# Layer 0's first two steps fed by 0/1 matmuls on chip, transposes in even steps, and a new order of GpSimd's work

**Profiler page.** The page is one execution under the profiler, slowest core; times in us unless marked ns, Lnnn a source line. Parts: engine busy times, 40 slices in busy tenths (PEclk is TensorE's granted clock), DMA queues, the critical chain, the costliest instruction groups (busy, mean ns, idle before and its releaser), DMA issues.

```text
span 1295.4 us, 13894 instructions
## 1 busy us (share of the span) xinstructions
PE 1140.9 (88%) x5008; PEld 363.1 (28%) x5008; DVE 1109.1 (86%) x505; ACT 840.0 (65%) x877; POOL 918.3 (71%) x582
## 2 busy tenths in 40 slices
PE   0029876999999999999999999999999999999998
PEld 0002221323233233323332323232332333223243
DVE  0018885999999999999999999999999999999800
ACT  0018754777777677767777777767777777677442
POOL 7746888688888788888888888887888884444200
PEclk9978987999999999999999999999999999999999
DMA  2462516444444354545454444434444545333100
GB/s 49 113 224 46 179 52 194 164 162 148 150 146 151 116 177 151 186 153 185 153 180 156 165 160 162 166 115 151 145 152 148 187 150 183 148 132 106 40 7 0
DMA packets 86254, 179.77 MB, mean 139 GB/s; under 512 B 17990, under 2 KB 64838, under 8 KB 69786
## 3 DMA queue, kind: packets, MB, share of 16 engines
q1 hardware_dynamic: 69484, 173.82, 37.3%
q0 software_dynamic: 16384, 4.23, 4.1%
q10 hardware_dynamic: 318, 0.85, 0.2%
HBM read 159.43 MB, written 19.41 MB: 138 GB/s over the span
## 4 chain that ended last, share of the span: by engine, by line
DVE 42%; issue 21%; DMA 20%; PE 9%; POOL 4%; SPq 3%; ACT 2%; ACTq 0%; DVEq 0%
DVE slot L395 40%; DMA rep_b<-rows_dram 16%; PE acc L455 4%; POOL emb L332 3%; DMA x_sb<-rows_dram 2%; SPq L206 1%; DVE z L412 1%; PE s_ps L534 1%; POOL pool_prod L353 1%; DMA rep_a<-rows_dram 1%; DVE z L405 1%; DMA rows_dram<-x0t 1%; SPq L224 1%; SPq L233 1%; PE tr L534 1%
## 5 line engine op out<-in xcount | busy, mean ns | idle before, releaser
L455 PE MATMUL acc<-slot,w_sb 128*64 128x512 f32 x3840 | 873.5, 600 | 47.1 <-DVE slot L395 46.3
L332 POOL DMA_INDIRECT emb<-in_tbl,ids_sb x512 | 485.7, 949 | 152.9 <-issue 148.9
L455 PEld LDWEIGHTS acc<-slot,w_sb 128*64 128x64 f32 x3840 | 262.4, 137 | 641.2 <-issue 440.5
L353 POOL TENSOR_TENSOR pool_prod<-s_sb,rep_b 128x4096 f32<-128x4096 f32 x32 | 286.9, 8965 | 122.7 <-PE acc L455 104.1
L395 DVE TENSOR_TENSOR slot<-x_ps,rep_b 128x2048 f32<-128x2048 f32 x128 | 286.7, 2280 | 13.6 <-issue 13.3
L395 DVE TENSOR_TENSOR slot<-x_ps,rep_a 128x2048 f32<-128x2048 f32 x128 | 286.6, 2280 | 6.3 <-ACT x_ps L608 6.3
L599 ACT ACTIVATE s_sb<-x_sb 32x1024 f32<-32x1024 f32 x256 | 270.2, 1055 | 4.1
L395 DVE TENSOR_TENSOR slot<-s_ps,rep_a 128x2048 f32<-128x2048 f32 x98 | 220.7, 2280 | 31.1 <-ACT s_ps L563 25.6
L395 DVE TENSOR_TENSOR slot<-tr,rep_a 128x2048 f32<-128x2048 f32 x62 | 139.0, 2280 | 67.5 <-ACT tr L563 60.2
L455 PE MATMUL acc<-pool_prod,w_sb 128*64 128x512 f32 x768 | 180.0, 604 | 14.1 <-POOL pool_prod L353 14.1
L587 ACT ACTIVATE x_sb<-acc 64x512 f32<-64x512 f32 x256 | 151.6, 592 | 41.8 <-PE acc L455 38.8
(11 more groups left out here) (42 smaller groups left out, 218.3 us busy)
## 6 DMA issues: line engine op xcount, KB each, us to landing
rep_a<-rows_dram SPq DMA_DIRECT2D x64, 1024.0 KB, 8.0
rep_b<-rows_dram SPq DMA_DIRECT2D x64, 1024.0 KB, 6.6
rows_dram<-x0t SPq DMA_DIRECT2D x128, 128.0 KB
emb<-in_tbl,ids_sb POOLq DMA_INDIRECT x512
partner<-rows_dram SPq DMA_DIRECT2D x60, 96.0 KB
partner<-rows_dram SPq DMA_DIRECT2D x30, 128.0 KB
partner<-rows_dram SPq DMA_DIRECT2D x60, 64.0 KB
partner<-rows_dram SPq DMA_DIRECT2D x66, 32.0 KB
```

Of the source, the lines that this page charges most:

```text
L332: nc.gpsimd.indirect_dma_start(emb[i % 2][:, m, :], None, tables[m][:, :], bass.IndirectOffsetOnAxis(ap=ids_sb[:, i % IDS, m:m + 1], axis= ...
L353: nc.gpsimd.tensor_tensor(pool_prod[layer][:, :, :, :], s_sb[layer][:, :, :].unsqueeze(2).broadcast_to([P, 2, n, CH]), rep_tiles(s, t, n), ...
L455: last = nc.tensor.matmul(bank[H * c:H * c + H, :], weight, moving[:, c, :], start=start, stop=stop)
```

**Timings so far.**

- time, median of 3 runs: 1295.27 us (1295.0 to 1295.48)
- profiled execution: time, span: 1297.09 us, 1295.4 us
- TensorE busy (matmul): 1140.9 us, 88%
- VectorE busy: 1109.1 us, 86%
- GpSimd busy: 918.3 us, 71%
- ScalarE busy: 840.0 us, 65%
- VectorE slot product, 128x2048: 2280 ns
- GpSimd indirect DMA (32 for a tile): 949 ns, x512
- GpSimd products, 128x4096 and 128x2048: 8965 and 4590 ns
- ScalarE copy to tr, and of x0t: 1101 and 1018 ns
- HBM read, written: 159.43 MB, 19.41 MB

**Computes.**

```python
e = jnp.stack([tbl_0[ids[:, 0]], ..., tbl_31[ids[:, 31]]], axis=1)      # 2048 x 32 x 16
x0 = xk = e
for W in (W0, W1, W2):             # 32x32x64, 32x64x64, 32x64x64
    xk = relu(einsum('bmd,bhd,mhk->bkd', x0, xk, W))
    outs.append(sum(xk, axis=2))
h = concatenate([concatenate(outs, axis=1), dense_ctx], axis=1)        # 2048 x 208
h = maximum(h @ W_top1 + b_top1, 0)
h = maximum(h @ W_top2 + b_top2, 0)
y = h @ W_top3
```

**Change tried.** In step 0 the partner rows and the four `rep_a` windows, and in step 1 the partner rows, no longer come through DRAM: the gathered tile is transposed once more, with the 32 fields on the partitions (`turn_fields`), ScalarE keeps that in SBUF, and matmuls with slices of a 0/1 matrix (`picks`, built by VectorE from the identity) put each pattern row in its place (`pick`, `keep_tile`). `rep_b` of step 0, and the windows of step 1, still come from DRAM; step 1's rows are stored ahead of step 0's. Of the second tile GpSimd gathers 22 fields, then makes its first product, then gathers the other ten; in each step its layer 1 product of s+1 comes before its layer 2 product of s, and half a tile is gathered one step sooner. The transposes of tiles 1 and 2 stand in layer 1 of steps 1 and 3, those of tiles 3 to 15 in layer 2 of the even steps 4 to 28; on SyncE's queue a turned tile's stores, windows and partner rows now follow each other directly (`turned_rows`). ScalarE's order in a step is moved to fit.

```diff
-EARLY_TURN = {0: (1, 5), 2: (2, 0)}
-LATE_TURN = {s: ((s + 3) // 2, 5) for s in range(3, STEPS - 4, 2)}
+TURN_IN_FIRST = {1: (1, 2), 3: (2, 2)}
+TURN_IN_SECOND = {s: (s // 2 + 1, 4) for s in range(4, STEPS - 2, 2)}
...
-    return 1 + sum(at < s for at in (*EARLY_TURN, *LATE_TURN))
+    return 1 + sum(at <= s for at in TURN_IN_FIRST) + sum(at < s for at in TURN_IN_SECOND)
...
-SINGLE_BLOCKS = tuple((g, i, i + 1, int(i >= g)) for g in range(P // QUAD) for i in range(QUAD // FB))
-FIRST_ON_SP = 6
+PICKS = ROWS + P
+SECOND_TILE_LEAD = 22
...
-        partner_ps = [s_ps if s == 1 else tr for s in range(STEPS)]
-        partner_sb = [x_sb[2] if s == 1 else partner for s in range(STEPS)]
-        partner_total = [16 * (len(SINGLE_BLOCKS) + len(PARTNER_BLOCKS) * s) for s in range(STEPS)]
+        partner_ps = [s_ps if s == 0 else tr for s in range(STEPS)]
+        partner_total = [16 * len(PARTNER_BLOCKS) * max(0, s - 1) for s in range(STEPS)]
+        fields = [of[0:M, :, :] for of in (x_sb[2], s_sb[2])]
+        picks = relu01[0:M, :, :].rearrange("p b d -> p (b d)")[:, 0:PICKS]
+        tile_banks = [x_ps, tr]
...
@@ -196,7 +202,8 @@
 
                 if s >= DRAM_STEPS:
                     at = s - DRAM_STEPS
-                    sp.wait_ge(partner_in, partner_total[at])
+                    if at >= 2:
+                        sp.wait_ge(partner_in, partner_total[at])
                     for g in range(len(GROUPS)):
                         sp.wait_ge(rep_a_in[at % NA][g], 16 * (at // NA + 1))
...
@@ -216,6 +223,8 @@
             def load_a(s, g):
 
                 t, n = GROUPS[g]
+                if s >= NA:
+                    sp.wait_ge(slot_full, x_slots_end(2, s - NA) + g + 1)
                 sp.dma_start(rep_a[s % NA][:, t:t + n, :], windows(s, t, n)).then_inc(rep_a_in[s % NA][g], 16)
 
             def load_b(s):
@@ -227,12 +236,22 @@
             def load_partner(s):
 
                 sp.wait_ge(rows_stored[s % 2], 16 * ROWS_DMAS * (s // 2 + 1))
-                sp.wait_ge(partner_shown, 1 if s == 2 else s)
-                sp.wait_ge(squared, 1 if s == 2 else s)
+                if s > 2:
+                    sp.wait_ge(partner_shown, s)
+                    sp.wait_ge(squared, s)
                 for g, lo, hi, shift in PARTNER_BLOCKS:
                     sp.dma_start(partner[QUAD * g + FB * lo:QUAD * g + FB * hi, :, :]
                                  .rearrange("p c n -> p (c n)"), partner_rows(s, lo, hi, shift))\
                         .then_inc(partner_in, 16)
+
+            def turned_rows(i):
+
+                store_rows(2 * i)
+                sp.wait_ge(rows_stored[0], 16 * ROWS_DMAS * (i + 1))
+                for g in range(len(GROUPS)):
+                    load_a(2 * i, g)
+                load_partner(2 * i)
+                store_rows(2 * i + 1)
 
             def store_z01(i):
 
...
@@ -259,45 +278,33 @@
                          allow_slow_non_contiguous=True).then_inc(weights_in, 16)
             sp.dma_start(wt3[:, :], w_top3.rearrange("(t p) o -> p (t o)", p=P),
                          allow_slow_non_contiguous=True).then_inc(weights_in, 16)
+            store_rows(1)
             store_rows(0)
-            sp.wait_ge(rows_stored[0], 16 * ROWS_DMAS)
-            load_a(0, 0)
-            for g, lo, hi, shift in SINGLE_BLOCKS[0:FIRST_ON_SP]:
-                sp.dma_start(partner[QUAD * g + FB * lo:QUAD * g + FB * hi, :, :].rearrange("p c n -> p (c n)"),
-                             partner_rows(0, lo, hi, shift)).then_inc(partner_in, 16)
-            load_a(0, 1)
-            store_rows(1)
             sp.wait_ge(rows_stored[1], 16 * ROWS_DMAS)
             for g in range(len(GROUPS)):
                 load_a(1, g)
+            sp.wait_ge(rows_stored[0], 16 * ROWS_DMAS)
             for s in range(2):
                 load_b(s)
-            for s in range(STEPS - 1):
-                if s >= 3 and s + 2 < STEPS:
+            for s in range(1, STEPS - 1):
+                if s in TURN_IN_FIRST:
+                    turned_rows(TURN_IN_FIRST[s][0])
+                if s % 2 == 1 and s + 2 < STEPS:
                     load_partner(s + 2)
-                if s % 2 == 0 and s >= 2:
+                if s % 2 == 0:
                     store_z01(s // 2 - 1)
                 if s % 4 == 1 and s >= 5:
                     store_z2((s - 5) // 4)
-                if s in EARLY_TURN:
-                    for half in range(2):
-                        store_rows(2 * EARLY_TURN[s][0] + half)
-                if s < 3:
-                    load_partner(s + 2)
-                if s >= 1:
-                    sp.wait_ge(slot_full, x_slots_end(2, s - 1))
-                    sp.wait_ge(pool_full[2], s)
-                    load_b(s + 1)
-                if s + 2 < STEPS:
+                sp.wait_ge(slot_full, x_slots_end(2, s - 1))
+                sp.wait_ge(pool_full[2], s)
+                load_b(s + 1)
+                if s in TURN_IN_SECOND:
+                    turned_rows(TURN_IN_SECOND[s][0])
+                elif s % 2 == 1 and s + 2 < STEPS:
                     for g in range(len(GROUPS)):
-                        if s >= 1:
-                            sp.wait_ge(slot_full, x_slots_end(2, s - 1) + g + 1)
                         load_a(s + 2, g)
-                if s in LATE_TURN:
-                    for half in range(2):
-                        store_rows(2 * LATE_TURN[s][0] + half)
-                if s % 2 == 0 and s // 2 + IDS < TILES:
-                    load_ids(s // 2 + IDS)
+                if s % 2 == 0 and s // 2 - 1 + IDS < TILES:
+                    load_ids(s // 2 - 1 + IDS)
 
             sp.wait_ge(slot_full, slots_end(2, STEPS - 3))
             sp.dma_start(z_all[H:H + D, 1, :], dense_t).then_inc(mlp_in, 16)
...
@@ -328,6 +335,8 @@
                 pool.wait_ge(ids_in[i % IDS], 16 * (i // IDS + 1))
                 if i >= 2:
                     pool.wait_ge(transposed, i - 1)
+                if i == 2:
+                    pool.wait_ge(fields_turned, 2)
                 for m in ms:
                     nc.gpsimd.indirect_dma_start(
                         emb[i % 2][:, m, :], None, tables[m][:, :],
@@ -360,17 +369,14 @@
             nc.gpsimd.affine_select(out=ident[:, :], in_=ident[:, :], compare_op=ALU.not_equal, fill=1.0,
                                     base=0, pattern=[[-1, P]], channel_multiplier=1).then_inc(ident_made, 1)
             gather(0, range(M))
-            gather(1, range(M))
+            gather(1, range(SECOND_TILE_LEAD))
             products(1, 0)
-            gather_half(4)
-            products(1, 1)
-            products(2, 0)
-            gather_half(5)
-            for s in range(1, STEPS):
-                products(2, s)
+            gather(1, range(SECOND_TILE_LEAD, M))
+            for s in range(STEPS):
                 if s + 1 < STEPS:
                     products(1, s + 1)
-                gather_half(s + 5)
+                products(2, s)
+                gather_half(s + 4)
 
         @block.vector
         def _(dve):
@@ -382,6 +388,8 @@
                     dve.wait_ge(slot_used, n - NSLOT + 1)
                 if of == "c":
                     dve.wait_ge(partner_shown, s + 1)
+                    if s < 2:
+                        dve.wait_ge(squared, s + 1)
                     dve.wait_ge(rep_a_in[s % NA][k], 16 * (s // NA + 1))
                     x = partner_ps[s]
                 elif of == "x":
...
@@ -411,6 +419,21 @@
                     dve.wait_ge(z2_stored, 32 * j)
                 nc.vector.tensor_reduce(z2[:, :], relu2[:, :, :], AX.X, ALU.add).then_inc(z2_summed, 1)
 
+            def copy_pick(of, at, n):
+
+                nc.vector.tensor_copy(picks[:, of:of + n], ident[0:M, at:at + n]).then_inc(picks_made, 1)
+
+            dve.wait_ge(ident_made, 2)
+            nc.vector.tensor_copy(picks[:, 0:P].rearrange("p (j n u) -> p j n u", j=M // FB, u=FB),
+                                  ident[0:M, 0:M].rearrange("p (j u) -> p j u", u=FB).unsqueeze(2)
+                                  .broadcast_to([M, M // FB, QUAD // FB, FB])).then_inc(picks_made, 1)
+            copy_pick(P, 0, FB)
+            for g, lo, hi, shift in PARTNER_BLOCKS:
+                for i in range(lo, hi):
+                    at = ROWS + QUAD * g + FB * i
+                    copy_pick(at + shift, FB * i, FB - shift)
+                    if shift:
+                        copy_pick(at, FB * i + FB - 1, 1)
             dve.wait_ge(w0_in, 16 * 3)
             nc.vector.tensor_tensor(w0_sb[:, :, :], w0_sb[:, :, :], w0_swap_sb, ALU.add).then_inc(w0_summed, 1)
             for s in range(2):
...
                 pe.wait_ge(gathered[i % 2], 16 * M * (i // 2 + 1))
-                if after is not None:
+                if i > 0:
                     pe.wait_ge(slot_full, slots_end(0, after))
                 of = emb[i % 2][:, :, :].rearrange("p m d -> p (m d)")
                 for j in range(M // FB):
@@ -448,6 +471,21 @@
```

(108 more changed lines are left out.)

**Predicted.** The prediction took VectorE to bound the kernel in the middle; from 1295.3 us it took off 46 us for the start and added 8 us for waits in the middle, giving 1257 us, range 1238 to 1281.

**After the run.** The edit cost 9.1% of the run time.

The changed kernel takes 1413.31 us (median of 4 runs, 1410.47 to 1415.95), against 1295.38 us before in the same comparison: a ratio of 1.091, 95% interval 1.0885 to 1.0935. It is slower by 118 us. The profiled execution took 1411.64 us, its span is 1409.8 us.

A forecast was written before the change was run, and what follows sets the result against it.

The forecast's parts named there:

- That VectorE bounds the middle: Middle: VectorE is busy 200.00 of 200 us, so nothing taken off other engines there pays.
- The price of the moved transposes: Middle, 13 even steps: slack and chain both some 20 us; about 0.6 us of waiting each time, 8 us in all.
- The start: Before about 240 us: 32 us gained by step 2's layer 0, 14 us more from less waiting, about 46 us.
- The 0/1 matmuls: Start: with transposes and seven or so ScalarE copies they replace the DRAM round trip; first product near 53 us.
- the waiting behind it: After step 2's layer 0 starts: VectorE's waiting falls from 21 us to 7 us, 14 us more gained.
- That GpSimd decides the start: Second tile: multiply after 22 gathers, last ten end near 88 us, step 2's layer 0 near 107 instead of 139.56.
- The warning sentence: Middle: chain exceeds slack by 4 us or more in 13 steps, giving back over 52 us, about 1301; slower 0.10.

**Why the prediction was wrong.**

The main cause of the 118 us: the transposes of tiles 3 to 15 were moved one step closer to the layer 0 that needs their rows, and the path from a transposed tile to that layer, about 20 us through DRAM, no longer fits into VectorE's work between the two. Before, a tile's x0t was copied at 598.00 us and its layer 0 started at 644.48 us, with no wait:

```profile
598.00 1.02 ACT L553 ACTIVATE x0t<-tr 64x1024 f32<-64x1024 f32 x1
...
644.48 4.48 DVE L395 TENSOR_TENSOR slot<-tr,rep_a 128x2048 f32<-128x2048 f32 x2
```

After, the same tile's x0t was copied at 664.29 us, VectorE ran out of other slots 13.7 us later, at 678.03, and its layer 0 started at 685.35. Two steps took 79.6 us instead of 69.3, 13 times over: 134 us lost in the middle against 21 us won at the start. Some 87 of the 134 us are this path and some 47 the gathers, which came later too (6.7 and 3.6 us of each two steps). With only the gathers put half a tile further ahead the kernel took 1363.5 us. With the transposes also back in the odd steps, together with the old orders of the queue and of ScalarE, and the new start kept, it took 1288.23 us. No run moved the transposes back alone; that it is their place that counts is read from the waits in front of layer 0, which that last run no longer has.

Step by step:

- **That VectorE bounds the middle** was right for the kernel before (busy 200.00 of 200 us from 400 us on). The forecast drew from it that work taken off other engines pays nothing there, and it did see that the moved transposes could make VectorE wait.
- **The price of the moved transposes was put at 0.6 us for each tile, 8 us in all. This is the step that failed:** it was 10.3 us for each, 134 us in all. VectorE's slack between the transposes and layer 0, and the chain that has to fit into it (the transposes, x0t, stores, windows and partner rows through DRAM, and ScalarE's copy), were both called "some 20 us", and their difference was taken for nothing. Counted in the kernel with the gathers half a tile further ahead, the slack was 19.9 us and the chain 25.7. The forecast's 5 us of stores and 5.5 us of issues were right (4.6 and 5.5 measured), and left some 9.5 us for the other links: TensorE's lag 3.7 us, transposes and x0t 2.2, the landing 8.6 from the last partner issue until ScalarE could copy, and the copy 1.1, which makes 15.6. The landing was the term left without a number. A difference of two nearly equal sums, each known to a few microseconds, was carried as a small number with a small error.
- **The gathers were not in that sum at all.** The description of the change says that half a tile is gathered one step sooner; by the diff (`gather_half(s + 4)` where `gather_half(s + 5)` stood) it is gathered one step later than before. It also comes behind products that themselves wait for the layer 0 just delayed, so the delay comes back: a lap of 80.0 us from one tile's layer 0 to the next's. Gathering half a tile further ahead took the gathers out of it and gave 3.6 us for each two steps (79.6 to 76.0, the kernel 1363.5 us). The other 6.7 us are the row chain with its after-effects: 5.2 us of wait in front of layer 0, 1.0 us for `x_ps` and 0.5 us for TensorE by VectorE's waits.
- **The start was forecast to win 46 us and won 21.** VectorE's first product came at 56.00 us (forecast 53), the second slot at 64.94 (57), step 1's first at 75.42 (63). The 0/1 matmuls were a mis-sized term. Four matmul records of one pattern tile took 1.88 us at the higher clock and 3.5 to 3.8 us at the lower, and four of the six tiles ran at the lower: the granted clock was 0.50 from 52 to 74 us, though TensorE had no gap longer than 1.3 us between 44 and 74 us. At 1.88 us each those four tiles would have ended about 7 us sooner, an estimate from these rows of TensorE's timeline:

```profile
49.55 1.88 PE L486 MATMUL x_ps<-x_sb,relu 32*128 32x512 f32 x4
51.26 3.48 PE L486 MATMUL tr<-x_sb,relu 32*128 32x512 f32 x4
...
60.07 3.61 PE L486 MATMUL tr<-x_sb,relu 32*128 32x512 f32 x4
```

- **Behind the start the same row chain stood twice more:** 19.8 and 20.1 us from the end of x0t to layer 0 for the second and third tile, with 14.04 and 13.14 us of VectorE's waiting in it. For the second tile the forecast had 14.5 us from x0t to layer 0, and for the waiting behind it 7 us in all. The second tile's layer 0 came at 125.04 us, 18 us later than forecast: 11.7 us because x0t came later (104.24 against 92.5), 6.3 because the chain took longer.
- **That GpSimd decides the start** (22 gathers, a product, ten gathers) was hardly so: it held the second tile's transposes up by 1.1 us, and with the whole second tile gathered first, step 2's layer 0 started at 124.30 instead of 125.04 us.
- **The warning sentence**, that the chain might exceed the slack by 4 us or more in each of the 13 steps, named the right mechanism and less than half its size. It should have had the larger chance. The trace of before had two passes of that path at the start, 18.6 us (47.49 to 66.07) and 22.1 us (117.41 to 139.56) from the end of x0t to the first product that reads the rows. The links ahead of that point, from the slot to the end of x0t, took 5.9 us where they were counted, and 18.6 us with these is already 4.6 us above the 19.9 us of slack.

In the middle the lower clock is a consequence and adds a little. In the 6 us that begin 2.5 us after each layer 0 that waited (the 13 even steps from 6 to 30), TensorE's granted clock was 0.52 to 0.72, a mixture of its two levels (1.2 and 2.4 GHz); 38 us after the same starts it was 1.00. Sixteen matmul records behind such a wait took 6.02 us (from 688.28 us), the same sixteen a step later 3.65 us (from 725.12 us). The mean of the middle was 0.95, and 0.99 where the waits in front of layer 0 were gone. The Trainium skill, page "TensorE: Matmul & The Clock Gate", Part 1, puts it as "the default state is throttled, and activity releases the throttle"; the rows of the middle agree. Why the clock stayed low from 52 to 74 us at the start, with TensorE at work, no run shows.

In the row chain, the program lets SyncE issue a load only when the stores of what it reads have landed: 4.6 us from the first store's issue to the first window's (643.90 to 648.48, with the gathers ahead), and 2.4 us from issue to landing for a 128 KB store by the changed kernel's list of DMA issues. The Trainium skill, page "DMA: Bandwidth & Descriptors", section "Anatomy of one DMA — SWDGE (gpsimd) path", gives a fixed cost of about 2.0 us for a DMA, most of it the receipt of the write, and says that waits on semaphores happen on the issuing sequencer. That section is on GpSimd's path; the 2.4 us of SyncE's stores, which hold the move of the data too, are near it.

Still open: why the partner set lands so late after its last issue: on average 8.6 to 8.7 us (8.3 to 9.0) where it stands behind 2 MB of windows, 7.6 to 7.7 us (6.5 to 8.9) where it stands ahead of them, in 13 tiles of each of the two kernels with either order. Standing behind the windows is then one microsecond of it and not the reason. The DMA figures point to the set itself, which no run tested: in the kernel with the gathers ahead and the partner transfers first, from 642 to 645 us, when these were the only large transfers in flight, the 16 DMA engines were 0.20 to 0.22 busy and moved 33 to 78 GB/s, while the windows (650 to 654 us with the gathers ahead alone) kept them 0.95 to 1.01 busy at 393 to 418 GB/s. The set is 512 KB, which at 78 GB/s takes 6.7 us, an estimate. From 648 to 652 us, before ScalarE's copy, it shared the engines with the windows and the next stores, which kept them busy (1.01 to 1.04).

**What to carry to other kernels.**

When a producer is moved closer to its consumer, write the chain between them as a list with a duration for every link, the landing of the last DMA included, and compare it with the busy time of the bound engine between the same two points; if the two agree within a few microseconds, expect a wait, not a fit, and multiply it by the number of times. Look also whether the producer's own inputs wait, through another engine's order, for the consumer of the round before: then the delay closes into a lap, and the lap's length sets the pace. An edit to the start and one to the steady part are judged apart, by the times at which the same instruction starts in both traces.

**What the runs showed that was not expected.**

Issuing seven small transfers ahead of 2 MB of window loads instead of behind them brought their use only from 8.6 to 7.6 us after the last issue on average, and the wait moved to the windows, which were used later; the seven together moved at most 78 GB/s while they were alone. And 0/1 matmuls ran at about half their speed (3.5 to 3.8 us for four records against 1.88 us), since TensorE's granted clock was 0.50 from 52 to 74 us, although it had hardly a gap there.
